# Spreading the queries' parts over two heads, fewer weight transfers, and another order of ScalarE's copies in an attention block

## The diff under test

Of the queries of the next turn's first pair, ScalarE copies one head's high part in each of two heads instead of both in one, and VectorE's low parts follow. In each head ScalarE makes the probabilities' high part first and copies the earlier output behind it. In the preparation W_O's high part is kept twice, on both sides of the low part, so that four transfers store it instead of eight; the first sequence's copy is issued ahead of the stores; ScalarE normalises the rows of three sequences (3, 5, 7) with a bias that VectorE makes. Behind the loop the last head's probabilities go ahead of the second normalisation's steps on TensorE, ScalarE and VectorE.

```diff
 # preparation
-qk_split, wo_split = sb("qk_made", [P, PAIRS, 4, P], F32R), sb("wo_made", [P, 2, PAIRS, D], F32R)
+qk_split, wo_split = sb("qk_made", [P, PAIRS, 4, P], F32R), sb("wo_made", [P, PAIRS, 3, D], F32R)
...
 @block.sync
+            sp.wait_ge(ln["split"], 1)
+            sp.dma_start(f32(keep["h_in"][:]), f32(keep["hT"][:, 0])).then_inc(keep["h_loaded"], 16)
             sp.dma_start(dram["qk_split"]..., f32(qk_split...)).then_inc(split_stored, 16)
             for u in range(2):
-                for part_of, half, block_of in ((0, 0, 0), (0, 0, 1), (0, 1, 0), (1, 1, 1)):
-                    sp.dma_start(heads[half * DH:(half + 1) * DH, :, block_of * D:(block_of + 1) * D],
-                                 f32(wo_split[u * DH:(u + 1) * DH, part_of])).then_inc(split_stored, 16)
-            sp.wait_ge(ln["split"], 1)
-            sp.dma_start(f32(keep["h_in"][:]), f32(keep["hT"][:, 0])).then_inc(keep["h_loaded"], 16)
+                for half in range(2):
+                    sp.dma_start(heads[half * DH:(half + 1) * DH],
+                                 f32(wo_split[u * DH:(u + 1) * DH, :, half:half + 2, :].rearrange("p g v n -> p g (v n)"))).then_inc(split_stored, 16)
 @block.scalar
             for n in range(8):
                 act.wait_ge(weights_done, n + 1)
+                if n >= 6:
+                    nc.scalar.activation(wo_split[:, 4 * (n - 6):4 * (n - 6) + 4, 1, :], made(n), ACT.Copy)
                 nc.scalar.activation(kept(n, 0), made(n), ACT.Copy).then_inc(weights_hi, 1)
+            def rows_by_act(b):
+                act.wait_ge(shifted, 2)
+                wait(act, ln["turned"], b + 1 - len(ln["rows_buf"]))
+                for t in range(NT):
+                    tile = b * NT + t
+                    last = nc.scalar.activation(buffer(ln["rows_buf"], b)[:, t, :], keep["x"][:, tile, :], ACT.Identity,
+                                                bias=shift[:, tile:tile + 1], scale=keep["rstd"][:, tile:tile + 1])
+                last.then_inc(act_rows, 1)
             for b in range(B):
                 ln_modulate(...)
                 if b < BY_POOL:
                     ln_hi(...)
+                if b + 2 in BY_ACT:              # (3, 5, 7)
+                    rows_by_act(b + 2)
 @block.vector
+            for g, tiles in enumerate(LN_GROUPS):
+                vec.wait_ge(ln["rstd"], g + 1)
+                nc.vector.scalar_tensor_tensor(shift[:, tiles], keep["mean"][:, tiles], -1.0, keep["rstd"][:, tiles],
+                                               ALU.mult, ALU.mult).then_inc(shifted, 1)
             for b in range(2, B):
-                ln_rows(nc, vec, keep, ln, LN_GROUP_OF[b], b)
+                if b not in BY_ACT:
+                    ln_rows(nc, vec, keep, ln, LN_GROUP_OF[b], b)
...
 # attention, ScalarE's turn
-                        if (s, u) == (1, 0) and not last:
-                            make_q_hi(i * 2 + 2, 0)
+                        if s == 1 and not last:
+                            make_q_hi(i * 2 + 2, 0, (u,))
                         for k, qt in enumerate(QT_ORDER):
                             if k == 2:
+                                if not (first and s == u == 0):
+                                    make_pt_hi(n - 1)
                                 if not (first and s == 0):
                                     copy_z(n - 2, u)
-                                if not (first and s == u == 0):
-                                    make_pt_hi(n - 1)
 # VectorE's turn
                         if (s, u) == (1, 0) and not last:
-                            make_qk_lo(i * 2 + 2, 0)
+                            make_k_lo(i * 2 + 2, 0)
+                        if s == 1 and not last:
+                            make_q_lo(i * 2 + 2, 0, (u,))
 # behind the loop: ScalarE
-            ln_modulate(nc, act, keep, ln2, 0, [proj(0)], SCALE_B, SHIFT_B)
             act.wait_ge(attended, 4 * TURNS)
             (the last head's z_hi and z_mix)
+            ln_modulate(nc, act, keep, ln2, 0, [proj(0)], SCALE_B, SHIFT_B)
 # VectorE
-            ln_rows(nc, vec, keep, ln2, 0, 0)
             make_pt_lo(4 * TURNS - 1)
-            add_and_measure(nc, vec, keep, 1, proj(1))
+            ln_rows(nc, vec, keep, ln2, 0, 0)
             (the last head's z_mix)
-            ln_rows(nc, vec, keep, ln2, 1, 1)
+            add_and_measure(nc, vec, keep, 1, proj(1))
             ln_split(vec, keep, ln2, 0)
             (the last turn added to acc)
+            ln_rows(nc, vec, keep, ln2, 1, 1)
 # TensorE
-            pe.wait_ge(summed, LAST)
-            ln_turn(nc, pe, keep, ln2, 0, [proj(0)])
             turn_probs(1, 4 * TURNS - 1)
             attend(3, 4 * TURNS - 1, LAST % 2)
+            pe.wait_ge(summed, LAST)
+            ln_turn(nc, pe, keep, ln2, 0, [proj(0)])
```

More of the change, by code:

```diff
@@ L139, in build, with ln_parts @@
         mix_experts(nc, dram, keep)
-def ln_parts(nc, part, name, depth):
+def ln_parts(nc, part, name, depth, late=False):
     bufs = dict(rows_buf=[part.enter_context(nc.sbuf_tensor(f"{name}_rows{i}", [P, NT, P], F32)) for i in range(depth)],
@@ L149, in ln_parts @@
     return bufs | {n: part.enter_context(nc.semaphore(f"{name}_{n}"))
-                   for n in ("stats", "moments", "rstd", "rows", "turned", "modulated", "hi", "split", "hi_late", "split_late")}
+                   for n in ("stats", "moments", "rstd", "rows", "turned", "modulated", "hi", "split") + (("hi_late", "split_late") if late else ())}
 def buffer(bufs, b):
@@ L188, in ln_rows, with ln_turn @@
     last.then_inc(sem["rows"], 1)
-def ln_turn(nc, pe, keep, sem, b, banks):
-    pe.wait_ge(sem["rows"], b + 1)
+def ln_turn(nc, pe, keep, sem, b, banks, rows=None):
+    pe.wait_ge(sem["rows"], b + 1 if rows is None else rows)
     wait(pe, sem["modulated"], b + 1 - len(banks))
@@ L245, in prepare @@
         emptied, split_stored = sem("emptied"), sem("split_stored")
-        ln = ln_parts(nc, part, "ln1", 3)
+        ln = ln_parts(nc, part, "ln1", 3, late=True)
+        BY_ACT = (3, 5, 7)
+        shift, shifted, act_rows = sb("ln_shift", [P, TILES]), sem("ln_shifted"), sem("ln_act_rows")
         block = part.enter_context(nc.Block())
@@ L254, in kept @@
                 return qk_split[:, 4 * g:4 * g + 4, 2 * lo + kind, :]
-            return wv_split[:, 2 * g:2 * g + 2, lo, :] if kind == 2 else wo_split[:, lo, 4 * g:4 * g + 4, :]
+            return wv_split[:, 2 * g:2 * g + 2, lo, :] if kind == 2 else wo_split[:, 4 * g:4 * g + 4, 2 * lo, :]
         def made(n):
@@ L292, in _ @@
             sp.wait_ge(staged, 2 * 16)
-            sp.wait_ge(split_stored, 9 * 16)
+            sp.wait_ge(split_stored, 5 * 16)
             sp.wait_ge(gates_stored, 16)
@@ L416, in _ @@
             for b in range(B):
-                ln_turn(nc, pe, keep, ln, b, bank[0:3])
+                by_act = sum(k <= b for k in BY_ACT)
+                wait(pe, act_rows, by_act)
+                ln_turn(nc, pe, keep, ln, b, bank[0:3], b + 1 - by_act)
 def residual_parts(nc, whole):
@@ L714, in make_k_hi, with make_q_hi @@
                 nc.scalar.activation(k_hi[s][:], proj(0), ACT.Copy).then_inc(k_hi_done, 1)
-            def make_q_hi(pair, s):
+            def make_q_hi(pair, s, heads=(0, 1)):
                 act.wait_ge(qk_made, pair * 2 + 2)
-                for h in range(2):
+                for h in heads:
                     nc.scalar.activation(q_both[s][rows_of(h), h, :], proj(1)[rows_of(h), :], ACT.Copy).then_inc(q_hi_done, 1)
@@ L788, in _, with make_k_lo, make_q_lo @@
             nc.vector.tensor_scalar(pt_lo[:, PT_ZERO:PT_OFF[3]], ident[:], 0.0, None, ALU.mult).then_inc(cleared, 1)
-            def make_qk_lo(pair, s):
+            def make_k_lo(pair, s):
                 vec.wait_ge(k_hi_done, pair + 1)
                 nc.vector.tensor_tensor(k_lo[s][:], proj(0), f32(k_hi[s][:]), ALU.subtract).then_inc(k_lo_done, 1)
-                for h in range(2):
+            def make_q_lo(pair, s, heads=(0, 1)):
+                for h in heads:
                     vec.wait_ge(q_hi_done, pair * 2 + (h + 1))
@@ L840, in turn @@
                         if (s, u) == (0, 1):
-                            make_qk_lo(i * 2 + 1, 1)
+                            make_k_lo(i * 2 + 1, 1)
+                            make_q_lo(i * 2 + 1, 1)
                         if (s, u) == (1, 0) and not last:
-                            make_qk_lo(i * 2 + 2, 0)
+                            make_k_lo(i * 2 + 2, 0)
+                        if s == 1 and not last:
+                            make_q_lo(i * 2 + 2, 0, (u,))
                         if (s, u) == (1, 1) and not first:
@@ L852, in turn @@
                             make_pt_lo(n - 1)
-            make_qk_lo(0, 0)
+            make_k_lo(0, 0)
+            make_q_lo(0, 0)
             make_v_lo(0, 0)
@@ L857, in _ @@
             invert(1, 4 * TURNS - 1, 1)
+            make_pt_lo(4 * TURNS - 1)
             ln_rows(nc, vec, keep, ln2, 0, 0)
```

(6 more changed lines are left out.)

## What the kernel has to compute

```python
h = layernorm(x) * (1 + ca) + sa                 # x: 8 x 512 x 128, mod from silu(c) @ wmod
k, q, v = (einsum('ihd,bpd->biph', W, h) for W in (W_K, W_Q, W_V))     # 16 heads of 64
scores = einsum('biph,biqh->biqp', k, q)         # causal mask, then / sqrt(64)
attn = softmax(masked scores)
z = einsum('biph,biqp->biqh', v, attn)
x = x + ga * einsum('df,bqf->bqd', W_O, z)
h = layernorm(x) * (1 + cb) + sb
x = x + gb * mixture_of_8_experts_top_2(h)       # router 128-512-8, experts 128-512-128
```

## Baseline

| | |
|---|---|
| median of three runs | 1060.99 us |
| the profiled execution | 1060.92 us, span 1058.9 us |
| PE busy | 946.4 us (89%) |
| DVE (VectorE) busy | 857.8 us (81%) |
| ACT (ScalarE) busy | 838.2 us (79%) |
| POOL (GpSimd) busy | 729.6 us (69%) |
| 300 to 394 us, inside the loop: PE, DVE, ACT, POOL busy | 93.58, 86.14, 88.53, 73.38 of 94.00 us |
| the same stretch: granted clock of PE | 1.00 |
| 20 to 50 us, in the preparation: PE, DVE, ACT, POOL busy | 10.55, 24.06, 11.77, 11.30 of 30.00 us |

### Profiler output for the unedited kernel

The page is one execution under the profiler, slowest core; times in us unless marked ns, Lnnn a source line. Parts: engine busy times, 40 slices in busy tenths (PEclk is TensorE's granted clock), DMA queues, the critical chain, the costliest instruction groups (busy, mean ns, idle before and its releaser), DMA issues. The chain is left out here.

```text
span 1058.9 us, 26709 instructions
## 1 busy us (share of the span) xinstructions
PE 946.4 (89%) x6072; PEld 850.4 (80%) x6072; DVE 857.8 (81%) x2528; ACT 838.2 (79%) x2090; POOL 729.6 (69%) x1056
## 2 busy tenths in 40 slices
PE   3279999999999999999999999999689967999980
PEld 3158888898889888898888888898578757988980
DVE  5668999999999999999998999999646735766775
ACT  2369999999999999999999999999554526977870
POOL 4227877787777877787777877787514674788880
PEclk9579999999999999999999999999887768999995
DMA  7666676776777677767677677776260129898736
GB/s 185 198 170 181 181 195 184 201 219 167 186 214 208 174 201 185 196 185 206 184 195 230 170 182 204 200 200 169 73 199 21 42 79 292 242 304 248 230 103 238
DMA packets 148994, 196.93 MB, mean 186 GB/s; under 512 B 21532, under 2 KB 97199, under 8 KB 148945
## 3 DMA queue, kind: packets, MB, share of 16 engines
q1 hardware_dynamic: 141136, 185.80, 63.2%
q0 software_dynamic: 4544, 8.47, 2.3%
q10 hardware_dynamic: 3264, 2.10, 0.7%
HBM read 79.55 MB, written 43.33 MB: 116 GB/s over the span
## 5 line engine op out<-in xcount | busy, mean ns | idle before, releaser
L663 POOL TENSOR_SCALAR probs<-probs,inv_sum 128x512 f32<-128x512 f32 (+3 forms) x512 | 264.8, 529 | 171.6 <-DVE inv_sum L815 171.5
L762 ACT ACTIVATE probs<-probs,neg_max 128x512 f32<-128x512 f32 (+3 forms) x512 | 284.4, 563 | 33.1 <-DVE neg_max L830 31.5
L830 DVE CUSTOM_DVE_ANT_0 probs<-ps_scores,mask 128x512 f32<-128x512 f32 (+3 forms) x512 | 237.0, 482 | 8.1 <-PE ps_scores L912 4.4
L811 DVE TENSOR_TENSOR pt_lo<-ps_probsT,pt_hi 128x384 fp32r<-128x384 f32 (+1 forms) x256 | 209.3, 823 | 36.7 <-ACT pt_hi L733 34.7
L733 ACT ACTIVATE pt_hi<-ps_probsT 128x384 fp32r<-128x384 f32 (+1 forms) x256 | 166.9, 705 | 14.3 <-PE ps_probsT L934 6.7
L674 POOL TENSOR_TENSOR z_mix<-z_rows,z_hi 64x512 fp32r<-64x512 f32 x127 | 163.7, 1289 | 19.1 <-POOL z_hi L672 2.4
L911 PE MATMUL ps_scores<-k_twice,q_both 128*128 128x256 f32 (+2 forms) x512 | 164.4, 332 | 6.5 <-DVE neg_max L830 2.3
L934 PE MATMUL ps_probsT<-ident,probs 128*128 128x128 f32 x1280 | 163.4, 275 | 0.0
L912 PE MATMUL ps_scores<-k_pad,q_both 128*128 128x256 f32 (+2 forms) x512 | 161.2, 325 | 0.0
L926 PE MATMUL ps_z<-pt_lo,values 128*128 128x256 f32 (+2 forms) x512 | 161.1, 325 | 0.0
L925 PE MATMUL ps_z<-pt_hi,values 128*128 128x256 f32 (+2 forms) x512 | 157.0, 328 | 2.9 <-DVE pt_lo L811 2.9
(11 more groups left out here) (217 smaller groups left out, 2208.8 us busy)
## 6 DMA issues: line engine op xcount, KB each, us to landing
k_twice<-k_hi SPq DMA_DIRECT2D x256, 128.0 KB, 2.7
hT<-split_weights SPq DMA_DIRECT2D x39, 512.0 KB
slots<-empty_records SPq DMA_DIRECT2D x32, 520.0 KB, 4.2
k_pad<-k_lo SPq DMA_DIRECT2D x128, 128.0 KB, 2.4
wo_in<-wo_split SPq DMA_DIRECT2D x32, 512.0 KB, 4.2
w_in<-qk_split SPq DMA_DIRECT2D x63, 256.0 KB, 2.7
z_mix<-z_hi SPq DMA_DIRECT2D x63, 256.0 KB, 2.9
split_weights<-weight_split SPq DMA_DIRECT2D x32, 256.0 KB, 3.8
```

The costliest lines, as they stand in the source:

```text
L663: nc.gpsimd.tensor_scalar(probs[u][:, at], probs[u][:, at], inv_sum[:, u, k:k + 1], 1.0, ALU.mult, ALU.mult).then_inc(normed, 1)
L762: nc.scalar.activation(probs[u][:, s_cols(qt)], probs[u][:, s_cols(qt)], ACT.Exp, bias=neg_max[:, u, k:k + 1], scale=-1.0, accum_out=row_s ...
L811: nc.vector.tensor_tensor(pt_lo[:, a:b], ps_pt[:, a:b], f32(pt_hi[:, a:b]), ALU.subtract).then_inc(pt_lo_done, 1)
L830: nc.vector.tensor_tensor_reduce(probs[u][:, s_cols(qt)], ps_s[k % 2][:, 0:WIDTH[qt]], mask[:, S - WIDTH[qt]:S], -SM_SCALE, HUGE, ALU.add, ...
```

## Measured

Run time went up by 0.68%.

The changed kernel takes 1070.49 us (median of four runs, 1069.74 to 1070.93) against 1061.61 us before: a ratio of 1.0068 with a 95% interval of 1.0037 to 1.0098. It is slower by 0.7%, where 1049 us were forecast.

A forecast was written before the change was run, and what follows sets the result against it. The prediction took the sync queue's issuing to hold up the preparation and the projection to pin TensorE in the loop. It summed 1060.99 - 6.5 (preparation) - 3.5 (loop's end) - 2 (loop) = 1049 us, range 1038 to 1059.

The forecast's parts named there:

- the filled gap: Loop: before the change, ScalarE's output copy (406.31 to 406.89) sat in a gap while ten transposes ran until 407.08.
- the 0.6 us: Loop: behind the high part, the output copy delays the next exponentials by about 0.6 us in two heads of four.
- regain most of it where a query copy left: Loop: ScalarE wins back most of the output copy's delay in the head that a query copy leaves.
- A gain of 2 us: Whole loop, 32 turns: net gain counted after the output copy's delay, with the prediction's largest doubt.
- The prediction's own sentence on the other side: Loop: 0.6 us lost in one head of every turn, unregained, loses 19 us, giving about 1070 us; slower had chance 0.10.
- The spreading of the queries: Loop: half of VectorE's 1.41 us for queries' low parts moves into the next head, worth perhaps 0.3 us a turn.
- the projection as a pin: Loop: the projection still pins TensorE, the reason given for pricing the moved query work at perhaps 0.3 us a turn.
- The preparation: Before the loop: four output-weight transfers instead of eight take 7.23 us off the sync queue; 6.5 us counted.
- The loop's end: Behind the loop: the new order takes most of TensorE's 5.2 us out of the last head's way; 3.5 us counted.

## Review

### Why the prediction was wrong

**The main cause.** ScalarE copies a head's output and makes the high part of the next probabilities, and the change put the copy behind. With the old order put back and the rest of the change kept, the kernel took 1053.7 us instead of 1070.5, and the loop 688.5 us instead of 705.1: the order costs 16.6 us, 0.52 us in each of 32 turns. Ahead of the high part ScalarE has to wait for TensorE's transposes; the copy used to fill that wait. In the changed kernel the wait is idle (47.8 us in 89 waits between 100 and 750 us), and the copy's half microsecond comes on top.

**Where it costs.** The first head of a turn is enough: the kernel before with the new order in that head alone took 1075.5 us, and its loop 705.5 us against 690.2. ScalarE's first exponentials of successive heads show where the time goes (means of 28 or 29 turns between 100 and 740 us):

| kernel | third to fourth head, us | fourth to first | first to second | second to third | turn |
|---|---|---|---|---|---|
| before | 5.00 | 5.07 | 5.90 | 5.69 | 21.64 |
| before, new order in the first head alone | 5.00 | 4.93 | 6.43 | 5.69 | 22.06 |
| changed, both query copies in one head again | 4.79 | 5.54 | 6.12 | 5.69 | 22.14 |
| changed | 5.55 | 5.54 | 6.12 | 4.93 | 22.14 |
| changed, old order | 5.62 | 5.11 | 5.87 | 5.01 | 21.61 |

With the new order in the first head alone, 0.53 us are lost between the first head and the second. From that head's high part on, ScalarE's next listed wait is the fourth head's, for VectorE's masks. It is 0.90 us, as before: VectorE is late as well, with its low parts of the queries 4.55 us ahead of the fourth head's first exponential in both kernels. So this idle time makes up nothing. With the new order in all four heads and the queries as before, 0.47 us are lost ahead of the first head and 0.22 us ahead of the second, and 0.21 us come back ahead of the fourth. One spare copy of 0.52 us of issue on ScalarE in the first head, with the old order, added 9.2 us; one of 0.61 us on GpSimd added nothing.

**The step that failed.** The prediction saw the filled gap and the 0.6 us, and then had ScalarE regain most of it where a query copy left. It does not. In the table, moving the query copy brings the third head 0.76 us nearer to the second (5.69 to 4.93), and the fourth head then comes 0.76 us later (4.79 to 5.55); the turn stays at 22.14 us, and the kernel at 1070.7 and 1070.5 us. The freed time became a wait: the third head's high part now waits 0.53 us for its transposes (all such waits are 47.8 us instead of 32.2), and the moved copy only fills part of the waits for VectorE's masks (9.5 us instead of 20.8). A gain of 2 us was counted in the loop, and 14.9 us were lost. The prediction's own sentence on the other side, 0.6 us lost in one head of every turn with nothing to regain it, is the mechanism that the runs show, with 0.52 us. That its time of about 1070 us also fits is partly luck: it reckoned with 19 us lost in the loop and 10 us gained outside it, and 14.9 us and 7.1 us were measured, beside 2 us in the experts that are not put down to the change.

**The spreading of the queries** was priced at 0.3 us a turn, 9.6 us in all. By itself it brought 0.03 us a turn (21.64 to 21.61). With it, and with the old order, VectorE waits 18.7 us for TensorE's scores between 100 and 750 us, against 2.6 before, and ScalarE's wait for masks stays (29.8 against 28.0). So the time that VectorE saved became a wait for scores:

```profile
401.99 0.69 DVE L854 CUSTOM_DVE_ANT_0 probs<-ps_scores,mask 128x512 f32<-128x512 f32 x1 [0.49 <-PE ps_scores L940]
```

TensorE starts these scores at 401.21 us, behind eight matmuls of the projection from 399.26 us on, with no wait of its own listed. The prediction had named the projection as a pin and lowered its price for it, but not to nothing.

**The preparation** was priced at 6.5 us, from the sync queue's issue time. That fell from 14.46 to 7.40 us, yet the attention began 0.98 us earlier and the first exponential 2.02 us. The step that failed took issuing for the limit. The four transfers move the same 2 MB as the eight, land 12.2 us after their issue instead of 8.2, and the sync engine waits 8.3 us instead of 2.8 for the gates behind them. The DMA engines, busy for 0.93 of the issuing time before, were still busy for 0.79 of the time from 41 to 52 us after: the issue was over, the data had not landed. Of starting transfers from several engines the Trainium skill (DMA: Bandwidth & Descriptors, section "Issuing engines are not separate DMA queues") says that it only saves the time to initiate them, "which is usually small relative to the DMA itself". No run here started a transfer from another engine; for one transfer the trace agrees on the proportion, with 1.81 us of issue against 8.2 us to landing.

**The loop's end** went as argued, with a term too small: 3.5 us were counted and 5.1 came (20.58 to 15.48 us). The last projection starts 5.6 us earlier (10.54 instead of 16.17 us behind the last but one low parts), and its eight matmuls took 2.1 us instead of 3.4; the normalisation behind it gave 1.9 us back. The shorter matmuls were not in the prediction. TensorE's granted clock was 0.58 over them before (771.80 to 775.30 us), mostly the lower of its two levels (1.2 GHz), and 1.00 after (779.00 to 781.20 us), the upper one (2.4 GHz); just ahead of them TensorE had stood idle for 1.71 us before and for 0.94 us after.

**An alluring wait.** TensorE's new wait for the keys (13.8 us in 29 waits) looked like the cause, being as large as the loss. Making the keys ahead of the copy removed it from the list and left the kernel at 1069.4 us. ScalarE's exponentials behind the copy were late by the same half microsecond as the keys, and in that kernel they still were. That both delays would each have cost the same time alone is likely, but was not shown.

**Whose time counts.** Between 100 and 740 us of the kernel before, TensorE's matmuls are busy 636.78 of 640 us, its weight loads 568.55 us, ScalarE 600.79 us and VectorE 586.83 us. The Trainium skill (Perfetto Trace Analysis, section "Identifying the Most-Contended Engine") takes occupancy for ScalarE and VectorE, and for TensorE the weight loads' share and the share of peak arithmetic rather than the matmuls' time. By occupancy and weight loads ScalarE comes first (94%, against 92% for VectorE and 89% for the weight loads), and the trace agrees as far as the spare copies go: more than half of a spare copy's time is lost on ScalarE, and none on GpSimd, busy for 493.90 us. No spare work was put on VectorE or TensorE.

**What stays open.** The spare copy on ScalarE cost 0.29 to 0.38 us a turn and not its 0.52. About 0.2 us came back ahead of the fourth head, where VectorE has waited for scores since the queries were spread. Whether the copy would cost its full time without the spreading was not run. A delay of GpSimd by more than 0.61 us was not run either; with the keys ahead of the copy it waits up to 1.1 us in a turn. What the DMA engines were held up by in the preparation was not tried.

### What to carry to other kernels

Before two steps of one engine change places, look at what each waits for: a step that is ready, standing in front of one that must wait, can be free, and behind it can cost its full time, 0.52 us a turn here. Ask then where that engine next has idle time to make it up, in the order of its own program, and whether that idle time is not a wait for an engine that is late by the same cause. What was taken off the engine somewhere else in the turn does not count by itself. A wait that appears with a loss, and is as large, is still only a suspect until it has been taken away alone: the 13.8 us of the keys were, and the loop stayed at 705 us.

### What had not been expected of the hardware

Four transfers of 512 KB took the sync queue 1.85 us each to issue (7.40 / 4), as eight of 256 KB did (1.81), so the issue did not go by bytes. The landing grew with them: 12.2 us against 8.2. The DMA engines were already at work before, with 274 GB/s from 32 to 47 us; after, they moved 371 GB/s from 33 to 41 us and 182 GB/s from 41 to 52 us. Halving the number of transfers halved the issue and moved the end by 0.98 us.
